# Router weights as the stationary operand, a two-step norm, and shared low weights in a five-stage language-model kernel

**Profile.** How to read it: one execution, slowest core, us unless ns; L and a number is a source line. 1 busy time by engine, 2 the same in 40 slices (tenths; PEclk the granted TensorE clock), 3 DMA queues, 4 the chain that set the end, 5 groups by cost and what they waited for, 6 DMA issues and landing times. The chain is left out here.

```text
span 2014.7 us, 36045 instructions
## 1 busy us (share of the span) xinstructions
PE 1627.0 (81%) x12288; PEld 1407.2 (70%) x12288; DVE 1318.2 (65%) x2546; ACT 964.4 (48%) x1777; POOL 753.4 (37%) x601
## 2 busy tenths in 40 slices
PE   5999999956999999868883649944888658699994
PEld 3777777745888888757763549943666458699994
DVE  4777777755666666458886427756777665288883
ACT  3444444423344433346661139942555412277783
POOL 3364646456222222010005246532111006557775
PEclk9999999978999999979995569976999859799997
DMA  7010100000000000081000235557900003356665
GB/s 255 1 40 1 39 0 18 0 3 2 1 1 0 0 0 0 1 302 54 2 1 15 80 92 87 89 113 271 325 4 2 5 0 116 116 110 115 114 119 85
DMA packets 77551, 129.92 MB, mean 64 GB/s; under 512 B 11384, under 2 KB 62848, under 8 KB 75520
## 3 DMA queue, kind: packets, MB, share of 16 engines
q1 hardware_dynamic: 51232, 92.23, 14.7%
q0 software_dynamic: 26176, 35.85, 9.7%
HBM read 92.21 MB, written 62.55 MB: 77 GB/s over the span
## 5 line engine op out<-in xcount | busy, mean ns | idle before, releaser
L334 DVE SCALAR_TENSOR_TENSOR u<-xp_ps,conv_w,u 128x508 f32<-128x508 f32 (+2 forms) x192 | 142.6, 743 | 32.6 <-ACT u L256 13.3
L2388 PE MATMUL m_up_ps<-m_x_hi,m_up_hi 128*128 128x256 f32 x504 | 148.6, 295 | 11.7 <-DVE m_x_lo L2167 11.7
L213 POOL TENSOR_TENSOR u<-u,gate 128x512 f32<-128x512 f32 x64 | 80.5, 1280 | 192.9 <-DVE u L346 192.9
L2388 PE MATMUL m_up_ps<-m_x_hi,m_up_lo 128*128 128x256 f32 x504 | 144.1, 286 | 0.0
L2388 PE MATMUL m_up_ps<-m_x_lo,m_up_hi 128*128 128x256 f32 x504 | 144.0, 286 | 0.0
L680 POOL TENSOR_TENSOR a_qk<-a_qk,a_turned 128x512 f32<-128x512 f32 x64 | 82.7, 1293 | 153.7 <-DVE a_turned L757 153.4
L482 PE MATMUL d_ps<-w_o,u 128*128 128x256 f32 x512 | 117.0, 387 | 14.0 <-POOL u L213 7.6
L482 PEld LDWEIGHTS d_ps<-w_o,u 128*128 128x128 f32 x512 | 97.7, 193 | 33.9 <-issue 20.8
L427 PE MATMUL xp_ps<-tok_x_hi,w_in_hi 128*128 128x512 f32 x256 | 108.9, 425 | 3.5 <-POOL w_in_lo L199 2.4
L2388 PEld LDWEIGHTS m_up_ps<-m_x_hi,m_up_hi 128*128 128x128 f32 x504 | 98.0, 194 | 12.2 <-DVE m_x_lo L2167 12.2
L2056 POOL DMA_INDIRECT sorted<-m_x_src,m_slot x64 | 63.8, 996 | 110.7 <-DVE m_slot L2318 91.5
(11 more groups left out here) (402 smaller groups left out, 5532.8 us busy)
## 6 DMA issues: line engine op xcount, KB each, us to landing
sorted<-in_empty SPq DMA_DIRECT2D x47, 273.0 KB, 15.4
m_xs<-sorted SPq DMA_DIRECT2D x47, 273.0 KB, 3.3
all_up<-in_m_up SPq DMA_DIRECT2D x16, 512.0 KB, 11.6
sorted<-in_empty SPq DMA_DIRECT2D x23, 265.0 KB, 16.3
m_xs<-sorted SPq DMA_DIRECT2D x23, 265.0 KB, 3.3
w_in<-in_w_in SPq DMA_DIRECT2D x4, 1024.0 KB, 7.2
m_all_up<-in_m_up SPq DMA_DIRECT2D x8, 512.0 KB, 9.7
m_all_dn<-in_m_dn SPq DMA_DIRECT2D x8, 512.0 KB, 10.5
```

Of the source, the lines that this page charges most:

```text
L213: pool.tensor_tensor(u[:, grp % 2, c, :], u[:, grp % 2, c, :], gate[:, grp % 2, c, :], ALU.mult).then_inc(y_ready, 1)
L334: last = dve.scalar_tensor_tensor(acc[:, :, back:], xin[:, :, :TOK - back], w(TAPS - 1 - back), acc[:, :, back:], ALU.mult, ALU.add)
L2388: last = pe.matmul(to, still(c, a), moving(c, b), start=(c == 0 and a + b == 0), stop=(c == n - 1 and a == 1))
```

**Timings so far.**

| what | value |
|---|---|
| median of three runs | 2017.07 us (2015.8 to 2020.3) |
| the profiled execution, its own time | 2016.47 us |
| its span in the trace | 2014.7 us |
| busy share: TensorE, VectorE, ScalarE, GpSimd | 81%, 65%, 48%, 37% |
| first attention: its first instruction | 449.85 us |
| first mixture: first instruction; the logits are taken up | 1069.89 us; 1124.2 us |
| second mixture: first instruction; last router product starts | 1600.17 us; 1637.1 us |
| last of the first mixture's constants there (GpSimd's wait ends) | 1078.25 us |
| granted TensorE clock, 1058 to 1159 us and 1612 to 1662 us | 0.5 of full speed |
| step of a 512-column product while each took 0.63 us | 0.43 us (459.31, 459.74, 460.16) |
| VectorE, two tensor operands and a scalar, 128 x 508 | 743 ns (mean of its group on the page) |

**Reference program.**

```python
h = h + _L0_attn_ref(_layernorm(h), L0_attn_w_qkv, L0_attn_w_out, L0_attn_b_out)   # first attention
...
attn_out = _attention(src, Wq, bq, Wk, bk, Wv, bv, Wo, bo)
x = _ln(src + attn_out, ln1_g, ln1_b)                     # first mixture: norm with gain and bias
gates = jax.nn.softmax(xf @ gW + gb, axis=-1)             # its router, 256 -> 8
top2_scores, top2_idx = jax.lax.top_k(gates, 2)
...
logits = x_flat.astype(jnp.float32) @ router_w.T          # second mixture's router, 256 -> 16
scores = jax.nn.sigmoid(logits)
```

**Modification.** In both mixtures the router's two parts become the stationary operand (8 or 16 columns) and the 256 tokens of a batch move: six products a batch where there were twelve. The logits come out as experts by tokens in `up_ps`; ScalarE copies them to `logitsT`, and TensorE turns them, two transposes a batch, into `r_ps` as before. In the first mixture the norm with its gain and bias is two VectorE operations for each tile (subtract the mean and multiply by the gain; multiply by the inverse deviation and add the bias), GpSimd has none of it, and the norm of one batch alternates with the low part of the one before. In the first attention VectorE makes the even low weights and GpSimd the odd ones, and `qk` isn't set to zero.

First attention:

```diff
         def _(pool):
             for old in stale:
                 pool.sem_clear(old)
-            pool.memset(vals[:, :, :, hd:hd + 1], 1.0)
-            pool.memset(qk[:], 0.0).then_inc(set_up, 1)
+            pool.memset(vals[:, :, :, hd:hd + 1], 1.0).then_inc(set_up, 1)
             def settle():
-                for i in range(nq):
+                for i in range(1, nq, 2):
                     pool.wait_ge(w_hi_ready, i + 1)
                     pool.tensor_tensor(w_lo[:, :, columns(i)], w_qkv[:, :, columns(i)],
-                                       w_hi[:, :, columns(i)].bitcast(F32), ALU.subtract).then_inc(w_lo_ready, 1)
+                                       w_hi[:, :, columns(i)].bitcast(F32), ALU.subtract).then_inc(w_lo_odd, 1)
             def step(s, j):
                 t = tile(s, 0)
...
             def softmax_in(t, s, j, b):
                 if isinstance(t, int) and t == 0:
-                    dve.wait_ge(w_lo_ready, nq)
+                    dve.wait_ge(w_lo_odd, nq // 2)
                 after(dve, s_full, t * nb + b + 1)
                 rows = probs[:, (j - 1) % 2, b * hb:(b + 1) * hb, :]
                 sc = s_ps[:, b % 2, :].rearrange("p (h t) -> p h t", h=hb)
...
                         work(t, s, j, i)
             def settle():
+                for i in range(0, nq, 2):
+                    dve.wait_ge(w_hi_ready, i + 1)
+                    dve.tensor_tensor(w_lo[:, :, columns(i)], w_qkv[:, :, columns(i)],
+                                      w_hi[:, :, columns(i)].bitcast(F32), ALU.subtract).then_inc(w_lo_even, 1)
                 statistics(OTHERS)
                 dve.wait_ge(consts_in, 16 * n_consts)
                 dve.wait_ge(set_up, 1)
...
                 if i == 0:
                     after(pe, x_lo_ready, t + 1)
                 if isinstance(t, int) and t == 0:
-                    pe.wait_ge(w_lo_ready, i + 1)
+                    pe.wait_ge((w_lo_even, w_lo_odd)[i % 2], i // 2 + 1)
                 prev, owner = (i - 2, t) if i >= 2 else (i - 2 + nq, t - 1)
                 if prev < qk_slices:
                     after(pe, qk_taken, owner * qk_slices + prev + 1)
```

First mixture:

```diff
         r_hi = k.sb("m0_r_hi", [P, KD, R], F32R)
         r_lo = k.sb("m0_r_lo", [P, KD, R], F32R)
         r_bias = k.sb("m0_r_bias", [P, R])
+        logitsT = k.over(sums_at + 8192, "m0_logitsT", [R, 2, SLOTS], F32)
         b_dn = k.sb("m0_b_dn", [R, D])
         ln = k.sb("m0_ln", [P, 4, D])
         lt = k.sb("m0_lt", [P, R, R])
...
             if x >= NX:
                 eng.wait_ge(up_full, 2 * (x - NX + 1))
             elif x >= 0:
-                eng.wait_ge(logits_full, x + 1)
+                eng.wait_ge(logitsT_full, x + 1)
         def slot_filled(eng, j):
             eng.wait_ge(slot_in[j % RING], 16 * (j // RING + 1))
...
         def _(pool):
             pool.wait_ge(consts_in, 16 * CONSTS)
             scaled = lambda n, tiles: ln[:, n:n + 1, :].to_broadcast([P, tiles, D])
-            for x in range(NX):
-                rows = x_src[:, H * x:H * (x + 1), 0:D]
-                pool.wait_ge(xn_ready, x + 1)
-                pool.tensor_tensor(rows, rows, scaled(0, H), ALU.mult)
-                pool.drain()
-                pool.tensor_tensor(rows, rows, scaled(1, H), ALU.add).then_inc(x_ready, 1)
+            pool.wait_ge(x_ready, NX)
             for g in range(GROUPS):
                 rows = res[:, g * TPG:(g + 1) * TPG, :]
                 last = pool.tensor_tensor(rows, rows, scaled(3, TPG), ALU.add)
...
                 x_free(act, x - 2)
                 act.activation(x_hi[:, x % 2], x_ps[:], ACT.Copy).then_inc(x_hi_ready, 1)
+            def copy_logits(x):
+                act.wait_ge(logitsT_full, x + 1)
+                after(act, logits_full, x - 1)
+                act.activation(logitsT[:, x % 2, :], up_ps[0:R, x % 2, 0:SLOTS], ACT.Copy).then_inc(logitsT_ready, 1)
+
             for x in range(NX):
                 high_part(x)
+                if x:
+                    copy_logits(x - 1)
+            copy_logits(NX - 1)
             act.wait_ge(score_in, 1)
             act.activation(score[:], score[:], ACT.Exp).then_inc(score_out, 1)
             for b in range(GROUPS):
...
                     dve.wait_ge(std_ready, x + 1)
                     dve.reciprocal(rstd[:, of], std[:, of])
                     dve.drain()
-                for i in range(H):
-                    t = x * H + i
-                    last = dve.tensor_scalar(x_src[:, t, 0:D], acc[:, t, :], mv[:, t, 0:1], rstd[:, t:t + 1],
+                here = range(x * H, (x + 1) * H)
+                for t in here:
+                    dve.scalar_tensor_tensor(x_src[:, t, 0:D], acc[:, t, :], mv[:, t, 0:1], ln[:, 0, :],
                                              ALU.subtract, ALU.mult)
-                last.then_inc(xn_ready, 1)
+                dve.drain()
+                for t in here:
+                    last = dve.scalar_tensor_tensor(x_src[:, t, 0:D], x_src[:, t, 0:D], rstd[:, t:t + 1], ln[:, 1, :],
+                                                    ALU.mult, ALU.add)
+                last.then_inc(x_ready, 1)
             def low_part(x):
                 dve.wait_ge(x_hi_ready, x + 1)
...
             statistics(range(H), var_ready)
             statistics(range(H, SEQS), var_ready)
-            for x in range(NX):
-                norm(x)
             dve.wait_ge(consts_in, 16 * CONSTS)
+            norm(0)
             dve.tensor_copy(r_hi[:], router[:])
             dve.drain()
             dve.tensor_tensor(r_lo[:], router[:], r_hi[:].bitcast(F32), ALU.subtract).then_inc(set_up, 1)
+            for x in range(1, NX):
+                norm(x)
+                low_part(x - 1)
+            low_part(NX - 1)
             dve.tensor_copy(tri_b[:], tri[:])
             dve.memset(ones_b[:], 1.0)
             dve.memset(ones[:], 1.0)
...
             dve.memset(going[:], 1.0)
             dve.drain()
             dve.memset(going[:, :, 0:1], 0.0).then_inc(set_up, 1)
-            for x in range(NX):
-                low_part(x)
             flat = lambda x: x[:].rearrange("p t r -> p (t r)")
             wide = lambda x: x[:].unsqueeze(2).to_broadcast([P, SEQS, R])
...
             def route(x):
                 pe.wait_ge(x_lo_ready, x + 1)
                 pe.wait_ge(set_up, 1)
+                after(pe, logitsT_ready, x - 1)
+                product(up_ps[0:R, x % 2, 0:SLOTS], KD, lambda kc, a: (r_hi, r_lo)[a][:, kc, :],
+                        lambda kc, b: (x_hi, x_lo)[b][:, x % 2, kc, :]).then_inc(logitsT_full, 1)
+
+            def turn_logits(x):
+                pe.wait_ge(logitsT_ready, x + 1)
                 for i in range(H):
                     t = x * H + i
-                    last = product(r_ps[:, t * R:(t + 1) * R], KD,
-                                   lambda kc, a: (x_hi, x_lo)[a][:, x % 2, kc, i * P:(i + 1) * P],
-                                   lambda kc, b: (r_hi, r_lo)[b][:, kc, :])
+                    last = pe.transpose(r_ps[:, t * R:(t + 1) * R], logitsT[:, x % 2, i * P:(i + 1) * P], ident[0:R, 0:R])
                 last.then_inc(logits_full, 1)
             def count():
...
                 turn(x)
                 if x:
                     route(x - 1)
+                if x > 1:
+                    turn_logits(x - 2)
             route(NX - 1)
+            turn_logits(NX - 2)
+            turn_logits(NX - 1)
             count()
             biases()
             turn(NX)
```

Second mixture; `route` and `turn_logits` are changed as in the first:

```diff
             if x >= NX0:
                 eng.wait_ge(up_full, 2 * (last_unit(x) + 1))
             elif x >= 0:
-                eng.wait_ge(logits_full, x + 1)
+                eng.wait_ge(logitsT_full, x + 1)
         def slot_filled(eng, x):
             eng.wait_ge(slot_in[(x - NX1) % RING], 16 * ((x - NX1) // RING + 1))
...
                 x_free(act, x - 2)
                 act.activation(x_hi[:, x % 2], x_ps[:], ACT.Copy).then_inc(x_hi_ready, 1)
+            def copy_logits(x):
+                act.wait_ge(logitsT_full, x + 1)
+                after(act, logits_full, x - 1)
+                act.activation(logitsT[:, x % 2, :], up_ps[0:R, x % 2, 0:SLOTS], ACT.Copy).then_inc(logitsT_ready, 1)
+
             for x in range(NX0):
                 high_part(x)
+                if x:
+                    copy_logits(x - 1)
+            copy_logits(NX0 - 1)
             act.wait_ge(logits_full, NX0)
             act.activation(score[:], r_ps[:, 0:SEQS * R].rearrange("p (t r) -> p t r", r=R),
                            ACT.Sigmoid).then_inc(score_out, 1)
...
                 turn(x)
                 if x:
                     route(x - 1)
+                if x > 1:
+                    turn_logits(x - 2)
+            turn_logits(NX0 - 1)
             count()
             for u in range(NU + 1):
                 if new_x(u + 1) is not None:
```

(9 more changed lines are left out.)

**Outcome.** New time over old: 0.9852, so faster.

The changed kernel takes 1988.03 us (median, 1986.12 to 1989.59), the kernel before 2018.68 us in the runs beside it (2015.8 to 2022.42). The ratio is 0.9852, with a 95% interval from 0.9837 to 0.9867: about 30 us faster. The profiled execution took 1988.81 us with a span of 1987.0 us, so between the two traces there are 27.7 us. The medians lie 30.7 us apart; the four runs of the kernel before spread over 6.6 us, and the traces can't show the 3 us between.

The account below looks back on a forecast made before the run. The prediction took each of three places to hold a whole stage waiting for one chain, so savings sum: 19 us (first mixture), 5 (second mixture) and 3.5 (first attention), 27.5 us in all, giving 1990 us, between 1983 and 1999.

Parts of the forecast that it names:

- The wait for the norm: First mixture: fourteen norms (16.70 us) delay the first low part to 1097.37; after the change it should end near 1083.3.
- The pace of the batches: First mixture's router loop: a batch should take about 2.6 us instead of 3.3, with the logits at 1104.
- the second mixture's term: Second mixture: TensorE's step goes from 3.3 to 2.6 us in seven batches, saving 5 us.
- The prediction's 2.5 us for TensorE's work on a batch: First mixture: six products at about 0.22 us, two small turns and the next turn take 2.5 us, just inside 2.6.
- The bias adds on the selection: First mixture: the residual's bias adds now fall on the selection and take 1 us off the 20 us saved.
- The first attention: Its start: low weights shared, GpSimd ends near 461.5, rotations start near 465, the third near 468.2, saving 3.5 us.

**Why the prediction was right in its total, and which steps were not.**

The prediction summed three terms, 19 us for the first mixture, 5 for the second and 3.5 for the first attention, and came to 1990 us, between 1983 and 1999; 1988.03 us were measured. The main cause of the gain is the first mixture, where the eight batches started earlier and followed one another faster. Between the two traces that stage lost 18.6 of 27.7 us, and the second mixture 5.9.

**The wait for the norm: right.** Before, VectorE's norms took 16.70 us for fourteen tiles beside GpSimd's multiplies and adds, and all of them stood ahead of the first low part, 27.5 us after the stage began. With the two-step norm on VectorE and the low parts between, it came after 13.25 us. With this part alone the kernel took 2001.27 us, a ratio of 0.9926, and the stage 15.2 us less.

**The pace of the batches: right in kind, the size too small.** The prediction gave 2.6 us a batch for 3.3, reckoned at TensorE's slow clock. The first two steps took 2.58 and 2.57 us, as reckoned. Then the granted clock rose: the six products stepped by 0.12 instead of 0.21 us, the four transposes took 0.63 instead of 1.09, and the step became 2.34 us, now VectorE's own work. In the second mixture, where VectorE's norm is shorter, it became 2.13 us. The same made the second mixture's term too small: 5 us were forecast, the sigmoid starts 7.0 us earlier and the stage is 5.9 us shorter. The prediction's 2.5 us for TensorE's work on a batch left under 0.1 us for the two small turns (six products at 0.22 us and the next turn's 1.11 make 2.43); a pair took 0.38 us at the slow clock and 0.28 at the full one. That did no harm, as TensorE waited for the low part all the same. With the first mixture's router alone stationary the kernel took 2006.65 us, with the second's alone 2012.19 us.

**The bias adds on the selection: mis-sized.** The prediction took off 1 us for GpSimd's adds to the residual, which now run beside VectorE's casts and selection. They cost 4.6 us up to the slots: two casts took 2.27 and 2.17 us, and a subtraction 1.45. With the adds cut to 8 of 256 columns these took 0.22, 0.17 and 0.29 us, the slots were cast 46.8 instead of 51.3 us after the stage began, and the stage took 280.34 instead of 283.86 us. Most of it, 3.4 us, came ahead of the selection: the two casts stand in VectorE's order between the last low part and the logits, which were taken up 35.3 us after the stage began, and 31.8 us with the adds cut. This error and the pace's go opposite ways and largely cancel in the first mixture, by luck: 19 us forecast, 18.6 measured. The adds also account for much of the 5.4 us by which the two parts of the first mixture bring less together (18.6 us) than one by one (24.0). With the norm alone the same casts were stretched, but beside TensorE's slower last products: the logits were taken up 4.8 us after the end of the last low part, 3.6 before the change. So the adds cost some 1.2 us there and 4.6 in the whole change, a difference of 3.4 by subtraction; no run shows where the other 2 us went.

**The first attention: the step that failed.** The prediction let GpSimd end its three low weights near 461.5, put VectorE's statistics back by 3.3 us for the other three, and let VectorE begin the rotations near 465 and the third at 468.2. Instead VectorE's statistics began 9 us later (461.13 instead of 452.12). Besides the three low weights a wait of 2.23 us for ScalarE's high parts stood ahead of them, and the two engines held each other up: VectorE's low weights took 2.94 us each beside GpSimd, 1.22 alone, and GpSimd's 3.0 where it had taken 2.35. The first rotation started at 468.21 and the third at 472.64, 23.0 us after the stage began, where it had been 22.0; TensorE, idle for 10.7 us, went on at the slow clock, a 512-column product every 0.43 us. The stage took 414.05 us instead of 413.60, so the 3.5 us did not come; in three other traces in which it is as before it took 413.1 to 416.1 us. With this part alone the stage took 414.11 us, and the whole 2013.6 us, a ratio of 0.9984 (0.9971 to 0.9996).

**What filled its place.** Two stages whose instructions are the same became 3.4 us shorter, at a slightly higher granted clock: the second attention from 206.46 to 204.94 us (0.92 to 0.93), the third from 227.81 to 225.92 (0.94 to 0.95). Most of both is gained at their end. The second attention was level with the one before until its fourteenth sequence (its result is added 185.9 us after the stage began in both traces); from 188 to 200 us of the stage the granted clock was 1.00, before 0.86. In the third it was 1.00 from 212 to 222 us of the stage, before 0.83. The third took 225.9 to 226.4 us in the four traces with a changed first mixture, and 227.3 or more in the others. So the total was hit partly by luck, through two misses that cancel: 3.5 us that did not come, and 3.4 that nobody had reckoned.

**What stays open.** Why the clock fell at the end of these stages in some traces and stayed up in others was not tried. The second attention took 204.9 us in all three traces with shared low weights, and 206.4 or more in the five without, but not in one way: with the attention part alone the clock fell at its end as before (0.86 from 188 to 200 us), and the 1.5 us came earlier, 1.1 of them by the first sequence. So it isn't shown that the sharing causes it. Nor is it settled what the attention part is worth: taking away the zeroing alone gave a ratio of 0.9982 (0.9968 to 0.9996), about as much as the whole part, though in one trace of each the first attention is no shorter. The traces suggest that the sharing took back what the removed zeroing gave: the result of the thirteenth sequence is added 374.6 us after the stage begins with the zeroing alone gone (one trace), 376.2 us with the low weights shared as well (in three traces), and 375.6 to 376.7 us in the four with the stage as before.

**What to carry to other kernels.**

Before a stage is reckoned by its busy times, find the first instruction that the loop waits for and ask what stands ahead of it in its engine's order; here 14 us lay in the queue before one subtraction. Work that is handed to GpSimd wasn't free here while VectorE ran beside it on data in SBUF (a low weight of 2.94 us instead of 1.22): look first for a place where VectorE works from PSUM or waits, and look at what GpSimd does next when its old work is taken away, since that will start earlier. And where a product is small on one side, let the long side move: the six products took half the time of the twelve at the same clock (each with a step of 0.21 us), and the clock rose besides.

**What the runs showed of the hardware that was not expected.**

Whether VectorE and GpSimd held each other up went by the kind of operands in these traces. Beside GpSimd's add, VectorE's casts took 2.27 and 2.17 us (0.22 and 0.17 alone), a subtraction with both inputs in SBUF 1.45 us (0.29), and a low weight 2.94 us (1.22); beside the same add the low part, which reads PSUM and one SBUF tensor, took 0.69 us as always, and a reduction 0.28. The Trainium skill says this in "SBUF — State Buffer", section "Who interferes with whom": a VectorE instruction with two SBUF inputs contends with a GpSimd instruction that reads SBUF, casts can contend as well, and one with at most one SBUF input outside the two-port modes does not. The trace agrees, with the numbers above.

TensorE's clock differed between the two forms of the router's products. With twelve products of 8 columns a batch it stayed at its lower level, 1.2 GHz (a granted clock of 0.50), through the whole 54.31 us to the logits, although from the first product on these and the turns followed one another without a gap for 25 us, one product every 0.21 us. With six products of 256 columns, which at first had the same step of 0.21 us, the second batch's products in the first mixture and the third batch's in the second already stepped by 0.12 us, at 2.4 GHz; the mean up to the logits was 0.74, and in the second mixture up to the sigmoid 0.77, where it had been 0.53.
